# Two attention layers on a graph: order of the first layer's start, place of the second layer's weight preparation, and slots of small jobs

## The edit

The start: `x` is loaded in two halves, layer 1's weights are loaded after the fourth piece of `adj`; TensorE makes the products `w_h` in other PSUM banks, between the transposes; ScalarE does the transposed copies ahead of the squares and converts the first two pieces of `adj` (VectorE converted the second), and VectorE takes half of the first row scores. Layer 1's weights are transposed and combined in pieces by TensorE in the small slots of the first pass (`jq` 2 to 6) and copied by ScalarE between conversions; their buffers move into `bt` and `A0s`. The squares of `code` move to later slots. The denominators' copy at the end of a pass waits for `den_used`, and `sums_out` stands one conversion earlier. `sums_T` makes the denominators in 4 matmuls with two columns where it made 8 with one. In layer 1 small jobs move by some slots, and the last `sums_T` follow the products of the first two tiles.

```diff
-            sp.dma_start(xs[:, :, :], x).then_inc(ld_x, 16)
+            sp.dma_start(xs[:, 0:NT // 2, :], x[:, 0:NT // 2, :]).then_inc(ld_x[0], 16)
...
-            sp.dma_start(qkv[:, :, :], QKV).then_inc(ld_w1, 16)
-            sp.dma_start(av[:, :, :, :], a1).then_inc(ld_w1, 16)
-            sp.dma_start(pw[:, :, :], Pw).then_inc(ld_w1, 16)
-            sp.dma_start(pb[:, :], Pb.partition_broadcast(P)).then_inc(ld_pb, 16)
+            sp.dma_start(xs[:, NT // 2:NT, :], x[:, NT // 2:NT, :]).then_inc(ld_x[1], 16)
...
+                if u == 4:
+                    sp.dma_start(qkv[:, :, :], QKV).then_inc(ld_w1, 16)
+                    sp.dma_start(av[:, :, :, :], a1).then_inc(ld_w1, 16)
+                    sp.dma_start(pw[:, :, :], Pw).then_inc(ld_w1, 16)
+                    sp.dma_start(pb[:, :], Pb.partition_broadcast(P)).then_inc(ld_pb, 16)
...
-                    for t in range(2):
-                        nc.scalar.activation(r[:, t * CH:(t + 1) * CH], ps[:, t, :], ACT.Relu, bias=dm[:, 1:2])\
-                            .then_inc(rrow_z, 1)
+                    nc.scalar.activation(r[:, 0:CH], ps[:, 5, :], ACT.Relu, bias=dm[:, 1:2]).then_inc(rrow_z, 1)
...
                 nc.scalar.activation(h0T[:, g * 4:(g + 1) * 4, :], ps[:, g, :].rearrange("p (q i) -> p q i", i=P), ACT.Relu)\
                     .then_inc(hT_sb, 1)
 
-            ln_square(0, 0, NT // 2)
             act.wait_ge(w0T_ps, 1)
             nc.scalar.activation(w0T[:, :], ps[0:F, 4, 0:F], ACT.Copy).then_inc(w0T_sb, 1)
             h0_transposed(0)
-            h0_transposed(1)
-            ln_square(1, NT // 2, NT)
             act.wait_ge(wa_ps, 1)
             for t in range(2):
                 half = slice(t * F, (t + 1) * F)
                 nc.scalar.activation(w0b[half, t, F:F + 2], ps[half, 4, F:F + 2], ACT.Copy).then_inc(wa_sb, 1)
+            h0_transposed(1)
+            ln_square(0, 0, NT // 2)
...
             h0_transposed(2)
             h0_transposed(3)
-            act.wait_ge(wT_ps, 1)
-            for dst, bank in ((qT, 4), (kT, 5)):
...
+            cast(0)
             act.wait_ge(rr_made, 1)
...
-            cast(0)
+            cast(1)
             act.wait_ge(dshift, 1)
             nc.scalar.activation(th0[:, :], d0[:, :], ACT.Exp, scale=1.0 - SLOPE).then_inc(dexp, 1)
+            rows_r(0)
             nc.scalar.activation(d0e[:, :], d0[:, :], ACT.Exp, scale=SLOPE).then_inc(dexp, 1)
-            rows_r(0)
             cast(2)
             cast(3)
             act.wait_ge(srow_ps, 1)
...
-            act.wait_ge(s_ps, 1)
-            nc.scalar.activation(ss[:, :, :], ps[0:F, 3, 0:2 * KHV].rearrange("p (t c) -> p t c", c=KHV), ACT.Copy)\
...
-            act.wait_ge(s_ps, 2)
-            act.wait_ge(consts, CONSTS)
...
             cast(4)
             cast(5)
             act.wait_ge(dexp, 2)
-            values0(2 * G8, NT)
...
+            def weights_qk():
+
+                act.wait_ge(wT_ps, 1)
+                for dst, bank in ((qT, 3), (kT, 4)):
...
+            def weights_v():
...
+            def weights_s():
...
-                act.wait_ge(t0_used, (q + 1) * NJ)
+                act.wait_ge(den_used, q + 1)
...
+                    if m == 0:
+                        act.wait_ge(t0_used, (q + 1) * NJ)
                     nc.scalar.activation(A0s[:, m, :], ps[:, bank, :], ACT.Copy).then_inc(a0_sb, 1)
 
...
-            SQUARES_AT = {(0, 3): 0, (0, 5): 1, (0, 7): 2, (1, 1): 3}
+            SQUARES_AT = {(0, 5): 0, (1, 1): 1, (1, 3): 2, (2, 0): 3}
...
                 if half == 0:
-                    if p == 0 and g == 1:
-                        h_positive()
+                    if p > 0 and g == 0:
+                        sums_out(p - 1)
+                    if p == 0 and g < 4:
+                        values0(2 * G8 + 4 * g, 2 * G8 + 4 * g + 4)
...
                 else:
-                    if p > 0 and g == 0:
-                        sums_out(p - 1)
+                    if p == 0 and g == 1:
+                        h_positive()
+                    if p == 0 and g == 2:
+                        weights_qk()
+                    if p == 0 and g == 3:
+                        weights_v()
+                    if p == 0 and g == 4:
+                        weights_s()
                     if p > 1 and g == 1:
                         pair_hT(p - 2)
...
                 rows(0, 4, H)
+                stage(0, 0, range(4, H))
+                mask(0, 2)
                 sums_out(NP - 1)
-                stage(0, 0, range(4, H))
                 pair_hT(NP - 2)
-                mask(0, 2)
...
-            dve.wait_ge(ld_x, 16)
             HT = NT // 2
+            dve.wait_ge(ld_x[0], 16)
             for n in range(2):
                 ln_step(n, 0, HT, 0)
+            dve.wait_ge(ld_x[1], 16)
...
+                dve.wait_ge(dexp, 2)
...
-            dve.wait_ge(dexp, 2)
-            values0(0, TG)
-            dve.wait_ge(raw_ld[1], 16)
-            nc.vector.tensor_scalar(pos[:, 0, :, CH:2 * CH], raw[:, 1, :, :], 0.0, None, ALU.max).then_inc(cast_v, 1)
+            dve.wait_ge(rrow_ps, 1)
+            nc.vector.tensor_scalar(r0[:, 0, CH:2 * CH], ps[:, 6, :], dm[:, 1:2], 0.0, ALU.add, ALU.max).then_inc(rrow_z, 1)
+            dve.wait_ge(raw_ld[0], 16)
+            classes(0).then_inc(code_v, 1)
+            dve.wait_ge(dexp, 1)
...
-                if num == 2:
-                    dve.wait_ge(s_ps, 2)
...
-            VALUES0_AT = {1: (TG, G8), 4: (G8, 2 * G8)}
+            VALUES0_AT = {0: (0, TG), 1: (TG, G8), 4: (G8, 2 * G8)}
...
-                    if p == 0 and jt % UJ == 2:
+                    if p == 0 and jt > 0 and jt % UJ == 0:
                         dve.wait_ge(raw_ld[2 * (jt // UJ) % RS], 16 * (2 * (jt // UJ) // RS + 1))
                         classes(jt // UJ).then_inc(code_v, 1)
...
-                    if p == 0 and jt == 31:
+                    if p == 1 and jt == 4:
...
+                    if p == NP - 1 and jt == 30:
+                        dve.wait_ge(bmE_ps, 1)
+                        link(nc.vector.tensor_copy(bmxE[:, :], ps[:, 5, P:P + H]))
+                        nc.vector.tensor_tensor(bt[:, 0:JE, 0:H], bt[:, 0:JE, 0:H],
+                                                bmxE[:, :].unsqueeze(1).to_broadcast([P, JE, H]), ALU.subtract)\
+                            .then_inc(tab_in, 1)
+                        link(nc.vector.tensor_tensor(bmcE[:, :], bmxE[:, :], cb[:, 0:H], ALU.add))
+                        nc.vector.tensor_scalar(bmnE[:, :], bmcE[:, :], -(1.0 - SLOPE), None, ALU.mult).then_inc(tab_in, 1)
+                    if p == 2 and jt == 12:
...
-            dve.wait_ge(bmE_ps, 1)
-            link(nc.vector.tensor_copy(bmxE[:, :], ps[:, 5, P:P + H]))
-            nc.vector.tensor_tensor(bt[:, 0:JE, 0:H], bt[:, 0:JE, 0:H],
-                                    bmxE[:, :].unsqueeze(1).to_broadcast([P, JE, H]), ALU.subtract).then_inc(tab_in, 1)
-            link(nc.vector.tensor_tensor(bmcE[:, :], bmxE[:, :], cb[:, 0:H], ALU.add))
-            nc.vector.tensor_scalar(bmnE[:, :], bmcE[:, :], -(1.0 - SLOPE), None, ALU.mult).then_inc(tab_in, 1)
...
-                FINISH_AT, LN_AT = {20: 0, 21: 1, 22: 2, 23: 3, 24: 4, 26: 5}, 33
+                FINISH_AT, LN_AT = {24: 0, 25: 1, 26: 2, 27: 3, 28: 4, 30: 5}, 37
...
-                pe.wait_ge(hT_sb, min(c + 1, LN0))
-                if c >= 4:
-                    pe.wait_ge(wT_sb, 4)
+                pe.wait_ge(hT_sb, c // 2 + 1)
+                pe.wait_ge(wa_sb, 2)
                 for q in range(2):
-                    last = nc.tensor.matmul(ps[:, c, 2 * q * (F + 2):2 * (q + 1) * (F + 2)],
+                    last = nc.tensor.matmul(ps[:, WH_BANK[c], 2 * q * (F + 2):2 * (q + 1) * (F + 2)],
...
-                    last = nc.tensor.matmul(ps[:, t // IB, t % IB * P:(t % IB + 1) * P],
+                    last = nc.tensor.matmul(ps[:, 5 + t // IB, t % IB * P:(t % IB + 1) * P],
...
-            pe.wait_ge(consts, CONSTS)
-            for _ in range(WARM):
-                nc.tensor.matmul(ps[:, 7, :], identF[:, :], Wb[:, :, :].rearrange("p h c -> p (h c)"), start=True, stop=True)
-            h_transposed(0)
-            h_transposed(1)
             pe.wait_ge(ld_w0, 48)
             nc.tensor.transpose(ps[0:F, 4, 0:F], w0b[0:F, 0, 0:F], identF[0:F, 0:F]).then_inc(w0T_ps, 1)
-            h_transposed(2)
-            h_transposed(3)
+            h_transposed(0)
             pe.wait_ge(w0T_sb, 1)
             for p0 in (0, F):
                 last = nc.tensor.matmul(ps[p0:p0 + F, 4, F:F + 2], w0T[:, :], a0s[:, :], start=True, stop=True)
             last.then_inc(wa_ps, 1)
-            pe.wait_ge(wa_sb, 2)
-
-            pe.wait_ge(ld_w1, 48)
-            for w in range(2):
-                for c in range(DC):
-                    nc.tensor.transpose(ps[:, 4 + w, c * (F + 1):(c + 1) * (F + 1)], qkv[:, w, c * P:(c + 1) * P],
-                                        identF[0:F + 1, 0:F + 1])
```

(180 more changed lines are left out.)

73 lines of the change are left out of this document (23 added, 50 removed).

## What the kernel has to compute

```python
# x (4096, 64), adj (4096, 4096) int32
def gat(h, adj, W, a):                       # layer 0
    Wh = h @ W
    e = (Wh @ a_src)[:, None] + (Wh @ a_dst)[None, :]
    e = where(e > 0, e, 0.2 * e)
    att = softmax(where(adj > 0, e, NEG_BIG), axis=1)
    return elu(att @ Wh)
def multi(h, edges, Q, K, V, a, Pw, Pb):     # layer 1: 8 heads, 8 edge classes
    S1, S2 = scores of h @ Qw + Qb and h @ Kw + Kb with a, by class and head
    kidx = clip(edges, 0, 7)
    e = leaky_relu(S1[i, kidx] + S2[j, kidx], 0.2), and 0 where edges < 0
    return softmax(e, axis=1) @ (h @ Vw + Vb) by head, @ Pw + Pb
x = x + gat(relu(layernorm(x)), adj, W0, a0)
x = x + multi(relu(layernorm(x)), adj, Qw, ..., Pb)
```

## Where the time went without the edit

| | |
|---|---|
| median of 3 runs | 653.76 us |
| profiled execution, its own time | 655.3 us |
| span of its slowest core (of 8: 644.8 to 653.4) | 653.4 us |
| TensorE matmul busy | 600.7 us (92%) |
| VectorE busy | 579.6 us (89%) |
| ScalarE busy | 421.0 us (64%) |
| mean granted TensorE clock, cores 0 and 4 / the others | 0.972 / 0.980 to 0.985 |
| chain that ended last | PE 68%, DVE 14%, ACT 8%, DMA 5%, issue 4% |

### Profiler output for the unedited kernel

One profiled execution on the slowest core, in us unless ns is written; L12 is line 12 of the kernel. 1 busy time (PEld: TensorE's weight loads), 2 busy tenths in 40 slices (PEclk: granted clock), 3 DMA queues, 4 the chain that ended last, 5 costly groups with the idle time before them and its releaser, 6 DMA issues.

```text
span 653.4 us, 9587 instructions; the slowest of 8 cores (644.8 to 653.4 us)
## 1 busy us (share of the span) xinstructions
PE 600.7 (92%) x3574; PEld 205.0 (31%) x3574; DVE 579.6 (89%) x862; ACT 421.0 (64%) x893; POOL 22.5 (3%) x19
## 2 busy tenths in 40 slices
PE   3889949998999997999998999999999999799993
PEld 2723214223322422532322233322333232232222
DVE  5699756898799698699979999999988999999977
ACT  3797798588477555636658865874865664566623
POOL 0000000000000000000000000000000008300001
PEclk9999978998999999599999999999999999999998
DMA  8979999999999733000000300000000000000000
GB/s 256 312 235 294 338 344 345 306 341 347 305 343 344 235 129 129 0 2 2 1 0 2 130 1 1 1 1 2 2 0 1 1 2 0 1 1 1 1 1 13
DMA packets 11622, 77.86 MB, mean 119 GB/s; under 512 B 2121, under 2 KB 2153, under 8 KB 2866
## 3 DMA queue, kind: packets, MB, share of 16 engines
q1 hardware_dynamic: 11570, 77.18, 35.3%
HBM read 76.88 MB, written 0.29 MB: 118 GB/s over the span
## 4 chain that ended last, share of the span: by engine, by line
PE 68%; DVE 14%; ACT 8%; DMA 5%; issue 4%; SPq 0%; DVEq 0%; ACTq 0%
PE ps L1434 33%; PE ps L1441 17%; PE ps L1254 6%; DVE T L838 6%; PE ps L1264 4%; DMA raw<-in_adj 4%; ACT pos L393 4%; DVE T L968 3%; PE ps L1475 2%; PE ps L1308 2%; ACT bt L478 1%; DVE T0s L968 1%; DMA xs<-in_x 1%; PE ps L1309 1%; ACT R L599 1%
## 5 line engine op out<-in xcount | busy, mean ns | idle before, releaser
L968 DVE SCALAR_TENSOR_TENSOR T<-R,th,M 128x512 f32<-128x512 f32 x336 | 234.0, 765 | 3.4 <-PE ps L1441 3.4
L838 DVE SCALAR_TENSOR_TENSOR T<-r,th,pos 128x1024 f32<-128x1024 f32 x128 | 158.3, 1278 | 21.6 <-PE ps L1254 9.5
L1434 PE MATMUL ps<-T,Ws 128*64 128x512 f32 x672 | 152.8, 599 | 1.4 <-DVE T L968 1.3
L393 ACT ACTIVATE pos<-raw 128x2048 bf16<-128x2048 int32 x63 | 118.1, 1907 | 50.6 <-DVE T L838 41.4
L623 ACT ACTIVATE Ws<-h,bt 128x64 f32<-128x64 f32 x512 | 129.4, 335 | 21.2 <-PE ps L1441 11.1
L1254 PE MATMUL ps<-T,wh 128*64 128x512 f32 x512 | 122.8, 613 | 8.2 <-DVE T L838 8.1
L968 DVE SCALAR_TENSOR_TENSOR T0s<-R,th,M 128x512 f32<-128x512 f32 x176 | 119.7, 744 | 4.2 <-PE ps L1441 2.0
L1441 PE MATMUL ps<-T,bt 128*32 128x512 f32 x672 | 81.7, 608 | 5.0 <-DVE T L968 5.0
L1434 PE MATMUL ps<-T0s,Ws 128*64 128x512 f32 x352 | 81.4, 601 | 4.6 <-ACT Ws L623 2.6
L613 ACT ACTIVATE M<-Mt,onesF 128x512 bf16<-128x512 bf16 x64 | 46.2, 722 | 52.1 <-DVE T L968 36.8
L1434 PEld LDWEIGHTS ps<-T,Ws 128*64 128x64 f32 x672 | 46.0, 137 | 102.7 <-issue 99.4
(11 more groups left out here) (222 smaller groups left out, 330.7 us busy)
## 6 DMA issues: line engine op xcount, KB each, us to landing
raw<-in_adj SPq DMA_DIRECT2D x64, 1024.0 KB, 15.7
R<-row_scores SPq DMA_DIRECT2D x3, 2048.0 KB, 8.5
r<-layer_row_scores SPq DMA_DIRECT2D x3, 512.0 KB, 19.4
xs<-in_x SPq DMA_DIRECT2D x1, 1024.0 KB, 6.9
qkv<-in_qkv SPq DMA_DIRECT2D x1, 390.0 KB
av<-in_a SPq DMA_DIRECT2D x1, 256.0 KB
row_scores<-sT SPq DMA_DIRECT2D x1, 144.0 KB
pw<-in_Pw SPq DMA_DIRECT2D x1, 128.0 KB
```

The costliest lines, as they stand in the source:

```text
L393: nc.scalar.activation(pos[:, u // 2 % PN, :, u % 2 * CH:(u % 2 + 1) * CH], raw[:, u % RS, :, :], ACT.Relu)\
L838: nc.vector.scalar_tensor_tensor(out=T0[:, num % TS, :], in0=r0[:, p % 2, :], scalar=th0[:, jt:jt + 1], in1=pos[:, (p * NG1 + jt // UJ) % ...
L968: p = nc.vector.scalar_tensor_tensor(out=T[u][:, h, :], in0=R[g % 2][:, h, :], scalar=th[:, jt, S * H + h:S * H + h + 1], in1=M[:, u, :], ...
L1434: last = nc.tensor.matmul(ps[p0:p0 + F, 3 * Q + hh // 2, :], Ws[:, u, h, :], T[u][:, h, :], start=(jt == j0), stop=(jt == j1 - 1))
```

## A guess before measuring

The prediction took TensorE to set the pace after 100 us, and VectorE's 47 us of work as pass one's floor. It summed 8 + 5 + 4 + 1 = 18 us, 653.8 to 635.8: 636 us, 8 in 10 between 625 and 648.

## Timing with the edit

New time over old: 1.0093, so slower.

The changed kernel takes 659.21 us (median of 4 runs, 658.59 to 660.17) against 654.05 us before (4 runs): a ratio of 1.0093 with a 95% interval of [1.0056, 1.0131]. It is 0.9% slower, and the interval leaves no gain; 636 us was forecast. The profiled execution took 658.59 us, with spans of 653.2 to 656.7 us and a mean granted clock of 0.961 to 0.973.

What follows compares the result with a forecast made beforehand.

Steps and rivals of the forecast that it cites:

- four gains: Start 8 us, pass one 5 us, pass boundaries 4 us, denominator matmuls 1 us: 18 us in sum.
- Products about 8 us earlier: Start: with layer 1's weights taken out and VectorE converting nothing, the products come about 8 us earlier.
- 5 us saved in pass one: Pass one: two squares leave, pieces of the weights come in; 5 us saved, second pass starting near 86 us.
- 4 us at the pass boundaries: Three pass boundaries: the separate semaphore lets the denominators' copy run under the last value products; 4 of 7.0 us back.
- Half of the small denominator matmuls go, 1 us: Denominators: half of their small matmuls go, counted as only 1 us, as VectorE and the transfers leave little room.
- Layer 1 only shifts its small jobs, nothing: Layer 1: its small jobs only shift, which was counted as nothing.
- The way to the slower side: Transfers bind pass one, late squares delay conversions, layer 1's clock drops: 655 us; within 1% 0.10, over 1% slower 0.03.
- Its first member, transfers that bind pass one: Pass one may stay bound by transfers, already at share 1.00 and 340 GB/s in 66 to 100 us.

## Looking back

### Why the prediction was wrong

The main cause of the outcome: the change puts small jobs at places in the queues where TensorE, which sets the pace, must wait for what stands behind them, and TensorE's granted clock falls to half at these waits or just behind them. There are four such places, with waits on the slowest core of 9.0, 4.4, 4.5 and 3.9 us: 21.8 us in all. The forecast added up four gains and put the new places of the small jobs at nothing; that is the step that failed. With the four places mended (weights' copies one group of conversions earlier and their use one slot later, the last square three groups earlier, the exponential ahead of the copy beside it, the early maximum asked for two slots later) the kernel took 645.05 us instead of 659.21. That is still 9 us above the forecast: the start gave 3.7 us where 8 were counted, and passes two and three together take 110.5 us where they took 108.1.

Time at half clock rose from 22.9 to 41.7 us (medians of the cores). In the changed kernel 6.8 us of it lie behind the first wait, 12.0 in pass three, 3.4 at each of the two others. Another 6.8 us lie at the first products, and no run here takes them away, not the one with the four places mended either: TensorE, rid of the weights' matmuls, waits 5.46 us for VectorE's first tiles where it waited 1.90, and the first eight products take 3.68 us where they took 1.94. What this costs was not measured by itself. On the other side, the kernel before had 10.2 us at half clock behind a wait of 6.2 us at the start of pass two, and both are gone.

How a loss divides into wait and clock can be read from TensorE's idle and busy time in a stage, where the work is the same. In the kernel before with only its last square moved, pass three is 9.7 us longer: TensorE is idle for 5.8 us instead of 2.5 and busy for 57.0 instead of 50.6, so about two thirds are the clock. Where the swap at the start of layer 1 gave 5.9 us back, 3.9 were idle time and 2.0 busy time. In pass four the wait is all of it: idle time went from 1.4 to 5.6 us, and the pass got 2.8 us longer.

Point by point:

- "Products about 8 us earlier": half right. The first tile came 3.7 us earlier (28.2 to 24.5 us, median of the cores), and so did the first product (30.55 to 26.90 us, both on core 3), which then ran at half clock. The start was misread at both ends: the tiles at 37.01 us were taken as the first with products behind them, because the chain of waits shows them, and the products at 98.75 us as the first of pass two. On the same core VectorE had begun at 28.7 us and TensorE at 31.27 us, and pass two's first products ran at 91.97 us, behind its first tiles at 89.43. So the length of pass one, about 61 us, came out near the measured 60.4 by luck, both ends being read late, by 8.3 and 6.8 us. The chain shows what ended last, not what began first. TensorE's timeline of the kernel before, core 0:

```profile
31.27 1.94 PE L1254 MATMUL ps<-T,wh 128*64 128x512 f32 x8 [1.90 <-DVE T L838]
...
91.97 3.44 PE L1254 MATMUL ps<-T,wh 128*64 128x512 f32 x8 [6.25 <-DVE T L838]
```

- "5 us saved in pass one": it kept its length, 60.4 and 60.2 us. In slot 4 TensorE met the small matmuls that combine layer 1's weights and waited 9.0 us (5.4 to 7.9 on the other cores) for ScalarE's copy of qT and kT, which stood behind conversions that needed later tiles and later pieces of `adj`. With the copy one group earlier and its use one slot later pass one took 56.6 us. The 3.8 us against before are near what was forecast; the forecast priced the pieces by their duration, "a few us", and didn't place them in order against ScalarE's queue.
- "4 us at the pass boundaries": the 7.0 us in which TensorE waited for the copied sums left the list of long waits. That the separate semaphore did this was not tested, and part of it may be due to the delays ahead of it: with the four places mended core 3 waits 3.4 us for the copied sums again. The same boundary got the last square in front of the copy of hT, and pass three grew from 53.1 to 58.9 us. The kernel before with only that square moved there took 663.48 us against 653.86 us, with pass three at 62.8 us instead of 53.1. The forecast's sum counted the moved squares as relief for pass one and nothing for where they went.
- "Half of the small denominator matmuls go, 1 us": not visible beside the rest.
- "Layer 1 only shifts its small jobs, nothing": wrong. The handover got 2.5 us shorter. The first tiles of layer 1 took 52.0 us instead of 47.4, since ScalarE's exponential, which VectorE's next tiles need, stood behind a copy that waits for TensorE; swapped, they took 46.1 us and the kernel 653.51 us. In pass four TensorE asked for the early maximum at slot 9, and VectorE makes it after the 27th tile, whose buffer comes free only with slot 9 itself: 4.5 us of wait that no speed of either engine removes. Asked for at slot 11, pass four took 49.9 instead of 53.4 us.
- The way to the slower side, put at 655 us, was near the outcome and named the late squares. But what TensorE waited for behind the square in pass three was the copy of hT, not a conversion, and the lower clock came mostly in passes one and three, not at the start of layer 1, where the median was 3.4 us at half clock before and after. Its first member, transfers that bind pass one, is not shown as a carrier of the loss: their share in 66 to 100 us fell from 1.00 to 0.77 on the slowest core and to 0.87 to 0.93 on the others. The conversions did wait longer for `adj`, 13.9 to 18.1 us up to 266 us instead of 7.6 to 9.2, so the transfers may limit what the earlier start can give.

The queues' part can be read in the Trainium skill, page "PSUM — Partial Sum Buffer", section "Engine vs sequencer instructions": the queues of ScalarE and VectorE are first in, first out, and matmuls start in program order. The trace agrees: the copy of hT, for which TensorE waited 4.4 us, ran only behind a 3.69 us square and two conversions of together 3.69 us. As to the clock, the Trainium skill, page "Perfetto Trace Analysis", section "Matmul Optimizations", says that TensorE's power follows its utilization, so matmuls should run back to back. Here all eight cores ran at half clock between 288 and 300 us, where TensorE was idle for 3.9 us, and with that wait taken away none did.

### What to carry to other kernels

Before a small job is moved to another slot of an in-order queue, list what stands behind it there and which engine needs that: 3.9 us of ScalarE work cost 9.6 us in front of a copy that TensorE waited for. A slot that asks for a value must lie at least one buffer's turn behind the slot that frees the buffer for its maker. And a forecast that gains time at a start must be checked against the timeline of each engine there, not against the chain alone.

### What the hardware showed beside that

- The clock behind a short wait differed from core to core, and the length of the wait alone does not tell it. In the kernel with the four places mended, core 3 waited 0.66 us at the small matmuls of pass three and kept its full clock; core 1 waited 1.58 us at the same place and then ran 10.2 us at half clock. Its pass three took 56.4 us against 51.6, and it was the slowest core. TensorE of core 3, then of core 1:

```profile
151.30 0.63 PE L1355 MATMUL ps<-pairI,A0s 128*128 128x64 f32 x4 [0.66 <-ACT hT L546]
...
154.38 1.06 PE L1308 MATMUL ps<-T,d0e 128*32 128x512 f32 x8
```

```profile
152.26 0.63 PE L1355 MATMUL ps<-pairI,A0s 128*128 128x64 f32 x4 [1.58 <-ACT hT L546]
...
156.84 1.94 PE L1308 MATMUL ps<-T,d0e 128*32 128x512 f32 x8
```

  But with the last square moved two groups on, five cores waited 1.44 us for this copy, and three of them then ran 10.2 us at half clock, two not at all. In the kernel before all eight cores waited 2.55 us for the copied sums in the same pass, and seven kept their full clock. What decides between them no run here shows.

- The clock did not come back at once when TensorE was busy again. In the changed kernel core 2 is busy 15.00 us of 15.00 from 155 us on, at a mean granted clock of 0.63:

```profile
155.00:170.00 15.00, 15.00 (x66) 6.36 (x70) 5.03 (x5) 5.08 (x4) 0.00 (x0) 0.63 1.00 330
```

Stretches at half clock lasted from 3.4 to 17.1 us in these runs; 17.1 us for one in the kernel before, on cores 0 and 4 at the start of layer 1.
